# Two attention encoders on one core: banks of the attends, orders of all engines, tables of bias and mask

**Trace summary.** One profiled execution on the slowest core, in us unless ns is written; L12 is line 12 of the kernel. 1 busy time (PEld: TensorE's weight loads), 2 busy tenths in 40 slices (PEclk: granted clock), 3 DMA queues, 4 the chain that ended last, 5 costly groups with the idle time before them and its releaser, 6 DMA issues.

```text
span 7007.0 us, 283199 instructions
## 1 busy us (share of the span) xinstructions
PE 6744.4 (96%) x97326; PEld 5658.6 (81%) x97326; DVE 5000.4 (71%) x18724; ACT 5480.9 (78%) x11268; POOL 4518.2 (64%) x4612
## 2 busy tenths in 40 slices
PE   0899999999999999999999999999999999999999
PEld 0688888888888888888888888888888888888887
DVE  0577777777777777777777777777777777777776
ACT  0588888888888888888888888888888888888887
POOL 0466666666666666666666666666666666666665
PEclk9899999999999999999999999999999999999999
DMA  0111111111111111111111111111111111111111
GB/s 30 38 48 47 50 47 46 49 47 47 49 47 47 48 47 48 47 48 49 47 47 49 47 47 49 47 47 49 47 47 49 47 48 48 47 49 47 48 49 37
DMA packets 604323, 327.23 MB, mean 47 GB/s; under 512 B 449870, under 2 KB 603856, under 8 KB 604048
## 3 DMA queue, kind: packets, MB, share of 16 engines
q1 hardware_dynamic: 604274, 326.57, 17.9%
HBM read 82.32 MB, written 38.54 MB: 17 GB/s over the span
## 4 chain that ended last, share of the span: by engine, by line
PE 78%; DVE 14%; issue 4%; SPq 2%; DVEq 1%; POOL 0%; ACT 0%; DMA 0%; ACTq 0%; POOLq 0%
PE ps L394 19%; PE ps L542 16%; PE ps_o L483 12%; PE ps L507 6%; PE ps L430 5%; PE ps L420 5%; DVE negmax L833 4%; PE ps L451 3%; PE ps L520 3%; DVE shifted L837 3%; PE ps L412 3%; PE ps L549 2%; SPq L285 2%; DVE bnM L808 2%; PE ps L521 2%
## 5 line engine op out<-in xcount | busy, mean ns | idle before, releaser
L671 ACT ACTIVATE probsT<-ps 98x392 f32<-98x392 f32 x2048 | 872.9, 491 | 631.7 <-PE ps L394 605.1
L935 POOL TENSOR_TENSOR rstdA<-var_epsA,minus_half 98x4 f32<-98x4 f32 x512 | 515.4, 1007 | 1314.4 <-DVE var_epsA L816 1314.4
L837 DVE TENSOR_TENSOR shifted<-ps,negmax 113x392 f32<-113x392 f32 x2048 | 1160.7, 567 | 212.9
L833 DVE TENSOR_REDUCE negmax<-ps 113x8 f32<-113x392 f32 x2048 | 1142.8, 558 | 22.0 <-PE ps L451 22.0
L688 ACT ACTIVATE hid<-ps,bfc 128x392 f32<-128x392 f32 x1536 | 876.4, 587 | 218.0 <-PE ps L523 213.9
L656 ACT ACTIVATE ps<-table 113x392 f32 (+1 forms) x2048 | 957.3, 494 | 57.5 <-DVE shifted L837 2.0
L664 ACT ACTIVATE probs<-shifted 113x392 f32<-113x392 f32 x2048 | 941.6, 520 | 8.1 <-DVE shifted L837 5.2
L394 PE MATMUL ps<-ident,probs 113*98 113x113 f32 x8192 | 938.6, 263 | 2.3 <-ACT probsT L671 1.7
L483 PEld LDWEIGHTS ps_o<-vM,probsT 98*49 98x49 f32 x32768 | 793.7, 125 | 105.2 <-issue 64.6
L483 PE MATMUL ps_o<-vM,probsT 98*49 98x50 f32 (+1 forms) x32768 | 851.4, 201 | 0.3 <-DVE o_norm L848 0.3
L394 PEld LDWEIGHTS ps<-ident,probs 113*98 113x98 f32 x8192 | 806.0, 130 | 11.1 <-ACT probs L664 3.4
(11 more groups left out here) (98 smaller groups left out, 14221.3 us busy)
## 6 DMA issues: line engine op xcount, KB each, us to landing
kM<-kT SPq DMA_DIRECT2D x512, 85.8 KB
vM<-vA SPq DMA_DIRECT2D x1024, 41.3 KB
vM<-vA SPq DMA_DIRECT2D x1024, 38.3 KB
x_in<-in_x SPq DMA_DIRECT2D x256, 147.0 KB
x_again<-in_x SPq DMA_DIRECT2D x256, 147.0 KB
kM<-kT SPq DMA_DIRECT2D x1024, 36.8 KB
x_keep<-x_next SPq DMA_DIRECT2D x256, 147.0 KB
out_y<-y_out SPq DMA_DIRECT2D x256, 147.0 KB
```

What stands on the lines that cost most here:

```text
L671: act.activation(probsT[:, unit_buffer(L, u), :, :, :], free(ps[bank_of[f"T{L}{u}"]][0:PT, 0:1], (SP, 4), (64, 2), (1, TOK)), ACT.Copy).th ...
L833: dve.tensor_reduce(negmax[:, buf, :], s, AX.X, ALU.max, negate=True).then_inc(s_mx[L], 1)
L837: dve.tensor_tensor(shifted[:, buf, :].rearrange("p (h k) -> p h k", k=TOK), s, free(negmax[:, buf, 0:1], (1, 8), (0, TOK)), ALU.add).then ...
L935: pool.tensor_tensor(rstd[n][:, :], var_eps[n][:, :], minus_half[:, :], ALU.pow).then_inc(s_rstd[n], 1)
```

**Starting point.**

| What | Value |
|---|---|
| median of 3 runs | 7013.29 us (7011.72 to 7016.43) |
| profiled execution: its own time | 7008.9 us |
| profiled execution: span | 7007.0 us |
| granted TensorE clock, mean | 0.994 |
| TensorE (PE) busy | 6744.4 us (96%) |
| ScalarE (ACT) busy | 5480.9 us (78%) |
| VectorE (DVE) busy | 5000.4 us (71%) |
| GpSimd (POOL) busy | 4518.2 us (64%) |
| hardware DMA queue | 326.57 MB, 17.9% of 16 engines' span |
| chain that ended last, by engine | PE 78%, DVE 14%, issue 4%, SP's queue 2% |

**Computes.**

```python
# encoder L0; L1 is the same with 12 heads and without the layer norm ahead of fc2
h = _ln(x, ln1_g, ln1_b)
...                                   # roll by -3, cut into windows of 49 tokens
qkv = h @ qkv_w + qkv_b
...
attn = jnp.einsum('wqhd,wkhd->whqk', q * scale, k)
attn = attn + rel_bias[None]
attn = attn.reshape(B, nW, NH, N, N) + attn_mask[None, :, None]
attn = jax.nn.softmax(attn.reshape(B * nW, NH, N, N), axis=-1)
o = jnp.einsum('whqk,wkhd->wqhd', attn, v).reshape(B * nW, N, C)
o = o @ proj_w + proj_b
...                                   # windows back, roll by +3
x = x + o
m = _ln(x, ln2_g, ln2_b)
m = jax.nn.gelu(m @ fc1_w + fc1_b, approximate=False)
m = _ln(m, ln3_g, ln3_b)              # L0 only
m = m @ fc2_w + fc2_b
return x + m
```

**Modification.** The attends of the first encoder keep bank 7, those of the second get bank 6, and all other uses share banks 0 to 5. The orders of all five engines are new: the scores (all of L0, half of L1) and the turning of the probabilities of L0 come one loop body earlier, and so does the MLP of both, all or part of it. The tables of bias (tab) and mask have 128 rows instead of 113, the mask is loaded in two halves, and these loads are issued from ScalarE's queue with a semaphore of their own, s_tables, on which VectorE waits only ahead of adding the two. The diff, cut; for ScalarE, VectorE and GpSimd only the new order is shown, and seeds, exps and shifts read the first 113 rows of the tiles that now have 128.

```diff
         NT = UNIT_COLS * NUNIT
-        table = sb("table", [SP, 2 * NT])
+        table = sb("table", [128, 2 * NT])
...
-        ps = [psum_bank(f"ps{n}") for n in range(7)] + [psum_bank("ps_o")]
-        ps_o = ps[7]
+        ps = [psum_bank(f"ps{n}") for n in range(8)]
...
         s_const = sem("s_const")
...
-        BANKS = [("sc00", 1, 5), ("sc01", 1, 3), ("xtM0", 2, 2), ("f1_2_1", 5, 1), ("sc10", 3, 6), ("sc11", 3, 4),
-                 ("sc12", 3, 0), ("f1_0_0", 2, 1), ("f1_1_0", 2, 2), ("f1_2_0", 2, 3), ("f2_1", 5, 1),
-                 ("sc13", 3, 5), ("sc14", 3, 2), ("sc15", 3, 6), ("xtM1", 4, 0), ("xtA0", 0, 3), ("T10", 3, 4),
-                 ("f2_0", 2, 1), ("T11", 3, 4), ("T12", 3, 2), ("T13", 3, 5), ("T14", 3, 3), ("T15", 3, 4),
-                 ("o1", 3, 7), ("T00", 1, 2), ("T01", 1, 6), ("f1_0_1", 4, 0), ("o0", 1, 7), ("oT1", 3, 5),
-                 ("k0", 0, 3), ("oT0", 1, 1), ("xtA1", 2, 0), ("f1_1_1", 4, 4), ("pj0", 1, 1), ("k1", 2, 2),
-                 ("v1", 2, 0), ("v0", 0, 5), ("q0", 0, 4), ("pj1", 3, 2), ("q1", 2, 4)]
+        BANKS = [("sc13", 3, 0), ("sc14", 3, 1), ("sc15", 3, 5), ("T10", 3, 2), ("xtA0", 0, 4), ("o0", 1, 7),
+                 ("o1", 3, 6), ("k0", 0, 4), ("q0", 0, 2), ("oT0", 1, 1), ("v0", 0, 4), ("T11", 3, 0),
+                 ("pj0", 1, 2), ("T12", 3, 1), ("xtM1", 4, 4), ("T13", 3, 0), ("sc00", 0, 3), ("sc01", 0, 1),
+                 ("T14", 3, 5), ("T15", 3, 0), ("xtA1", 2, 4), ("f1_0_1", 4, 0), ("k1", 2, 3), ("xtM0", 1, 2),
+                 ("oT1", 3, 4), ("q1", 2, 5), ("f1_1_1", 4, 0), ("f1_0_0", 1, 1), ("f1_1_0", 1, 2), ("pj1", 3, 3),
+                 ("f1_2_1", 4, 4), ("f1_2_0", 1, 1), ("v1", 2, 3), ("sc10", 2, 0), ("sc11", 2, 5), ("sc12", 2, 2),
+                 ("f2_1", 4, 1), ("T00", 0, 0), ("T01", 0, 4), ("f2_0", 1, 3)]
         bank_of = {use: n for use, _, n in BANKS}
+        O_BANKS = sorted({bank_of["o0"], bank_of["o1"]})
...
             return u + L * UNITS[0]
-        loads = [(ident[:, :], d["ident"]), (t_in, d["tab"]), (table[:, :], d["mask"])]
+        tables = [(t_in, d["tab"])] + [(table[:, v * NT:(v + 1) * NT], d["mask"][:, v * NT:(v + 1) * NT]) for v in (0, 1)]
+        loads = [(ident[:, :], d["ident"])]
         for L in (0, 1):
             loads += [(par96[L][:, :], d[f"par96_{L}"]), (par128[L][:, :], d[f"par128_{L}"]),
                       (rows[L][:, :], d[f"rows{L}"]), (wproj[L][:, :], d[f"wproj{L}"])]
-        NCONST = 16 * len(loads)
-        NMEMSET, NW_BROW, NW = 12, 4, 21
+        NCONST, NTABLES = 16 * len(loads), 16 * len(tables)
+        NMEMSET, NW_BROW, NW = 11 + len(O_BANKS), 4, 21
         def iterate(eng, body):
...
         def _(sp):
             for dst, src in loads:
                 sp.dma_start(dst, src).then_inc(s_const, 16)
-            sp.wait_ge(s_w, NW_BROW)
-            for L in (0, 1):
-                sp.dma_start(wqkv[L][C:C + 1, :], brow[L][0:1, :]).then_inc(s_brow, 16)
             def strip_of(x, tensor):
                 if x.known:
...
             def body(i):
-                s0, s1, s3, s5 = Strip(i, 0), Strip(i, 1), Strip(i, 3), Strip(i, 5)
+                s0, s1, s2, s3, s5 = Strip(i, 0), Strip(i, 1), Strip(i, 2), Strip(i, 3), Strip(i, 5)
                 load(s0)
-                variants(s1, 0)
-                variants(s3, 1)
                 keep(s3)
+                spread_v(s1, 0)
+                load_residual(s1)
                 spread_v(s3, 1)
+                variants(s0, 0)
+                variants(s2, 1)
                 store(s5)
-                load_residual(s1)
-                spread_v(s1, 0)
             iterate(sp, body)
             sp.wait_ge(s_store, 16 * ns)
...
             pe.wait_ge(s_brow, 32)
-            for bank in ps[:7]:
-                mm = pe.matmul(bank[:, 0:4 * SP], ident[:, :], free(ident[:, 0:1], (0, 4), (1, SP)), start=True, stop=True)
+            for n in range(8):
+                if n in O_BANKS:
+                    continue
+                mm = pe.matmul(ps[n][:, 0:4 * SP], ident[:, :], free(ident[:, 0:1], (0, 4), (1, SP)), start=True, stop=True)
             mm.then_inc(s_wps, 1)
...
                     for n in range(heads // 2):
                         i = head // 2 + n
                         col = (first + p) * VC[L] + i * width
                         for h in (0, 1):
-                            mm = pe.matmul(ps_o[HALF[h]:HALF[h] + TOK, col:col + width],
+                            mm = pe.matmul(g[HALF[h]:HALF[h] + TOK, col:col + width],
                                            probsT[:, unit_buffer(L, u), p * heads // 2 + n, h, :],
...
                 mm.then_inc(s_f2[L], 1)
             def body(i):
-                s0, s1, s2, s3, s4, s5 = Strip(i, 0), Strip(i, 1), Strip(i, 2), Strip(i, 3), Strip(i, 4), Strip(i, 5)
-                scores(s1, 0, (0, 1))
-                xT(s2, "M0")
-                fc1(s5, 1, 2)
-                scores(s3, 1, (0, 1, 2))
-                fc1(s2, 0, 0)
-                fc1(s2, 0, 1)
-                fc1(s2, 0, 2)
-                fc2(s5, 1)
+                s0, s1, s2, s3, s4 = Strip(i, 0), Strip(i, 1), Strip(i, 2), Strip(i, 3), Strip(i, 4)
                 scores(s3, 1, (3, 4, 5))
+                probs_turn(s3, 1, 0)
+                xT(s0, "A0")
+                attend(s1, 0, 0)
+                attend(s1, 0, 1)
+                attend(s3, 1, 0)
+                k(s0, 0)
+                q(s0, 0)
+                o_turn(s1, 0)
+                v(s0, 0)
+                probs_turn(s3, 1, 1)
+                project(s1, 0)
+                probs_turn(s3, 1, 2)
                 xT(s4, "M1")
-                xT(s0, "A0")
-                probs_turn(s3, 1, 0)
-                fc2(s2, 0)
-                probs_turn(s3, 1, 1)
-                probs_turn(s3, 1, 2)
                 probs_turn(s3, 1, 3)
+                attend(s3, 1, 1)
+                attend(s3, 1, 2)
+                scores(s0, 0, (0, 1))
                 probs_turn(s3, 1, 4)
                 probs_turn(s3, 1, 5)
-                attend(s3, 1, 0)
-                attend(s3, 1, 1)
-                attend(s3, 1, 2)
+                xT(s2, "A1")
                 attend(s3, 1, 3)
                 attend(s3, 1, 4)
                 attend(s3, 1, 5)
-                probs_turn(s1, 0, 0)
-                probs_turn(s1, 0, 1)
                 fc1(s4, 1, 0)
-                attend(s1, 0, 0)
-                attend(s1, 0, 1)
+                k(s2, 1)
+                xT(s1, "M0")
                 o_turn(s3, 1)
-                k(s0, 0)
-                o_turn(s1, 0)
-                xT(s2, "A1")
+                q(s2, 1)
                 fc1(s4, 1, 1)
-                project(s1, 0)
-                k(s2, 1)
+                fc1(s1, 0, 0)
+                fc1(s1, 0, 1)
+                project(s3, 1)
+                fc1(s4, 1, 2)
+                fc1(s1, 0, 2)
                 v(s2, 1)
-                v(s0, 0)
-                q(s0, 0)
-                project(s3, 1)
-                q(s2, 1)
+                scores(s2, 1, (0, 1, 2))
+                fc2(s4, 1)
+                probs_turn(s0, 0, 0)
+                probs_turn(s0, 0, 1)
+                fc2(s1, 0)
             iterate(pe, body)
         @block.scalar
         def _(act):
+            for dst, src in tables:
+                act.dma_start(dst, src).then_inc(s_tables, 16)
+            act.wait_ge(s_w, NW_BROW)
+            for L in (0, 1):
+                act.dma_start(wqkv[L][C:C + 1, :], brow[L][0:1, :]).then_inc(s_brow, 16)
             act.wait_ge(s_wps, 5)
             act.wait_ge(s_w, NW)
...
                        .then_inc(s_ge[L], 1)
             def body(i):
+                s0, s1, s2, s3, s4 = Strip(i, 0), Strip(i, 1), Strip(i, 2), Strip(i, 3), Strip(i, 4)
                 seed(s3, 1, 3)
                 seed(s3, 1, 4)
                 seed(s3, 1, 5)
                 exps(s3, 1, 1)
                 exps(s3, 1, 2)
+                probsT_out(s3, 1, 0)
                 turned(s0, "A0")
+                k_out(s0, 0)
+                q_out(s0, 0)
+                o_out(s1, 0)
+                seed(s0, 0, 0)
+                exps(s3, 1, 3)
+                v_out(s0, 0)
+                probsT_out(s3, 1, 1)
+                probsT_out(s3, 1, 2)
                 turned(s4, "M1")
+                seed(s0, 0, 1)
                 exps(s3, 1, 4)
                 exps(s3, 1, 5)
                 probsT_out(s3, 1, 3)
                 probsT_out(s3, 1, 4)
                 probsT_out(s3, 1, 5)
+                turned(s2, "A1")
                 gelu(s4, 1, 0)
+                k_out(s2, 1)
+                turned(s1, "M0")
+                q_out(s2, 1)
                 o_out(s3, 1)
+                gelu(s4, 1, 1)
+                gelu(s1, 0, 0)
+                gelu(s1, 0, 1)
                 seed(s2, 1, 0)
                 seed(s2, 1, 1)
                 seed(s2, 1, 2)
+                gelu(s1, 0, 2)
+                gelu(s4, 1, 2)
+                exps(s0, 0, 0)
```

(113 more changed lines are left out.)

**Estimate beforehand.** The prediction took table loading to bound the start and the tensor engine, busy 496.39 of 500 us, the strips. 7013 us less 141 for the start, with zero for the strip, gave 6872 us, range 6835 to 6940.

**Effect.** Run time went down by 2.4%.

| What | Kernel before | Changed kernel |
|---|---|---|
| median | 7014.86 us (4 runs) | 6849.54 us (4 runs, 6847.36 to 6851.04) |
| ratio, 95% interval | | 0.9764 (0.9747 to 0.9781) |
| span of the profiled execution | 7007.0 us | 6846.5 us |
| TensorE busy over the span | 96% | 97% |
| VectorE busy over the span | 71% | 76% |

What follows compares the result with a forecast made beforehand.

Steps and rivals of the forecast that it cites:

- The start: Before the first strip: tables in 128 rows take 16 to 24 us, so the first strip starts 135 to 150 us earlier.
- The credit for the queue: At the start: with Scalar's queue the tables load beside the small loads instead of ahead of them; not sized apart.
- The strip: In the repeated loop: new orders and banks can win under 0.8%, about 50 us over the span; taken as zero.
- The new wait: In each strip: a new wait of some tenths of a microsecond, as likely as a small gain; zero taken.
- The way to the other side: In the loop: six ring banks too few, TensorE waits; at 1 us in each of 256 strips 7128 us; slower 0.06.

**Why the prediction was right, and where it was off.**

**The main cause.** The tables of bias and mask had 113 rows and were moved at 27 GB/s with 0.06 of the DMA engines' time, about what one engine of sixteen gives. In 128 rows they move at about 300 GB/s with a share of 0.8, and the setup ends 146.1 us earlier (its last matmuls start at 41.85 instead of 187.99 us). The kernel before with the table changes alone took 6865.75 us against 7011.24, so they give 145.5 of the 165.3 us; with the 128 rows alone, in the old queue, it took 6867.84 us. The rest comes from the new orders and banks. The Trainium skill, on the page "DMA: Bandwidth & Descriptors", section "Why a DMA increments its semaphore by 16 and not by 1", says that a transfer is split over the largest number of engines up to 16 that divides the outermost dimension on both of its sides, which for 113 rows is one and for 128 sixteen. The trace agrees: the share went from 0.06 to 0.78.

**The start: right.** The prediction put the first strip at 45 to 60 us after a transfer of 16 to 24 us, with the setup block of 27 us kept. The last load that the setup needs was in by 22.65 us, and the setup ended at about 49 us. The forecast for this part was 141 us; 145.5 were measured with the table changes alone.

**The credit for the queue: unneeded.** The prediction counted on the tables' own queue to move them beside the small loads. With 128 rows in the old queue alone the kernel took 6867.84 us, as good as with both; with 113 rows on the new queue it took 7001.2 us, 10 us less than before. Those 10 us come from the part of the setup ahead of the table step, which then ran from 124.6 us on beside the transfer instead of behind it. The other queue's 1 MB came in so late, most likely, because its loads need the engine that the tables fill: from 60 us on both queues together moved 26 to 29 GB/s. The trace does not name the engines, so this reason is argued. The Trainium skill, on the same page, section "Issuing engines are not separate DMA queues", says that all queues end on the same 16 engines and interleave, and that issuing from several saves only the time of issuing. The trace agrees: on the second queue the tables of 113 rows were in only at 170.4 us.

**The strip: the mis-sized term.** The prediction took zero for new orders and banks. It held that they could win at most some 50 us, because TensorE was busy 496.39 of 500 us and its recorded waits were 7.1 us in 1,000. The new orders and banks with the old tables took 22.4 us off (6988.85 against 7011.24 us, 15 to 33 by the interval): inside that bound, but not zero. This term makes up nearly all of the 22.5 us between the forecast of 6872 and the measured 6849.54 us. What the bound missed is how a busy share is read: the time of overlapping matmuls counts as busy also when their successors start late. Two stretches of the timeline show it. First the kernel before, then the changed one, both in the first MLP layer (start, length, in brackets idle and releaser):

```profile
3025.08 0.34 PE L521 MATMUL ps<-xnT_high,wfc_low 96*128 96x392 f32 x1
3025.26 0.34 PE L523 MATMUL ps<-xnT_low,wfc_high 96*128 96x392 f32 x1
3025.78 0.42 PE L520 MATMUL ps<-xnT_high,wfc_high 96*128 96x392 f32 x1 [0.18 <-DVE shifted L837]
```
```profile
3018.87 0.34 PE L526 MATMUL ps<-xnT_low,wfc_high 96*128 96x392 f32 x1
3019.04 0.34 PE L523 MATMUL ps<-xnT_high,wfc_high 96*128 96x392 f32 x1
3019.22 0.34 PE L524 MATMUL ps<-xnT_high,wfc_low 96*128 96x392 f32 x1
```

Undisturbed, these matmuls start 0.18 us apart. Before, one starts 0.52 us after its predecessor: 0.34 us lost, of which the row shows 0.18 as idle. Counted from start to start, the six groups of this layer and the q of the second encoder take 5.08 us per strip before and 4.05 after, where they stand in longer runs; the attends of both encoders grow from 3.19 to 4.00 us, the new wait of 0.52 among them. The rest gives back another 0.1 us. So five times the bound was won in one place, 1.03 us per strip against 0.2, and most of it was spent again in others. The same counting over all strips from 1000 to 6000 us gives 5.10 and 4.05 us, and 3.19 and 4.01 us for the attends. That the earlier starts make up the loop's gain is argued from these sums; no run tried it apart, and none separates the orders from the shared banks.

**The new wait: foreseen, and cheap.** The prediction held a new wait of some tenths of a microsecond per strip to be as likely as a small gain. Both came: 0.52 us for the copies of v in a strip that is 0.10 us shorter all the same. Issuing those copies earlier gained only 0.08 us per strip; TensorE then waited 0.45 us for VectorE's normalise.

**The way to the other side: not taken, but real.** The prediction priced waits for too few banks at 1 us per strip. Six banks proved enough: the time per strip fell. Nor did they make TensorE wait: its only recorded wait in the loop was the one for v. A bank too few does cost that much and more in another place: with both attends in one bank under the new order the kernel took 7744.56 us, 895 us more than the changed kernel or 3.5 us per strip, about half of it a wait of 2.33 us for VectorE's normalise and half the fall of the granted clock to 0.50 that comes with it.

**What to carry to other kernels.**

Look at the DMA share of the start before anything in the loop: a share of 0.06 is about one engine of sixteen, and padding 113 rows to 128, 13% more bytes, made the transfer about ten times faster, where a second queue did next to nothing. A TensorE that is 99% busy can still lose time; count from start to start of its matmuls, and see whether they are as far apart as the undisturbed ones. When one wait is taken away, look for the next loop of nearly the same length before crediting its whole length.

**What the runs showed of the hardware.**

A slow transfer of 113 rows on one queue held up loads of 96, 97 and 128 rows on another: with tables of 128 rows this 1 MB was in by 22.45 us, with tables of 113 rows only at 124.6 us. And TensorE's granted clock fell to 0.50 at waits of 2.33 us, some falls up to 1.0 us before the wait's end, in 187 of 255 strips of 28 to 31 us, for 0.93 in the mean, while waits of 0.52 us in every strip left it at 1.00 in the loop; the falls cost nearly as much as the waits.
